# Row transposes moved from the projection into the chunks of a scan

**Trace summary.** One profiled execution on the slowest core, in us unless ns is written; L12 is line 12 of the kernel. 1 busy time (PEld: TensorE's weight loads), 2 busy tenths in 40 slices (PEclk: granted clock), 3 DMA queues, 4 the chain that ended last, 5 costly groups with the idle time before them and its releaser, 6 DMA issues. The chain is left out here.

```text
span 647.0 us, 29616 instructions
## 1 busy us (share of the span) xinstructions
PE 518.0 (80%) x12222; PEld 366.8 (57%) x12222; DVE 466.6 (72%) x1436; ACT 368.8 (57%) x1173; POOL 342.6 (53%) x596
## 2 busy tenths in 40 slices
PE   0399999896458888888888888888786799769996
PEld 0144444343447787787777777777674344355552
DVE  6466888887547888888888888888884457527441
ACT  0344443322436777777777788877674386353432
POOL 1258888766325555555555555555653475402223
PEclk9999999989555555555555555555556899969998
DMA  9101111111840000000000000000005100000112
GB/s 343 70 0 42 41 37 38 41 33 34 178 102 4 1 1 1 1 1 1 1 0 1 1 1 1 0 2 1 0 4 216 65 1 2 0 1 33 67 59 105
DMA packets 9991, 24.68 MB, mean 38 GB/s; under 512 B 1973, under 2 KB 2638, under 8 KB 9678
## 3 DMA queue, kind: packets, MB, share of 16 engines
q1 hardware_dynamic: 9934, 24.01, 12.2%
HBM read 11.42 MB, written 4.19 MB: 24 GB/s over the span
## 5 line engine op out<-in xcount | busy, mean ns | idle before, releaser
L801 PE MATMUL PS<-work 32*32 32x32 f32 x4064 | 84.1, 238 | 40.1 <-DVE work L963 31.9
L801 PEld LDWEIGHTS PS<-work 32*32 32x32 f32 x4064 | 80.3, 152 | 51.5 <-issue 48.6
L1036 POOL TENSOR_TENSOR work<-work,mask 128x256 f32<-128x256 f32 x64 | 46.7, 730 | 91.1 <-DVE work L963 72.2
L790 PE MATMUL PS<-work 64*32 64x64 f32 x2048 | 69.3, 310 | 17.8 <-ACT work L1107 14.5
L790 PEld LDWEIGHTS PS<-work 64*32 64x32 f32 x2048 | 55.6, 164 | 24.7 <-issue 23.2
L813 PE MATMUL PS<-work 32*64 32x32 f32 x2016 | 68.3, 292 | 1.0 <-issue 1.0
L813 PEld LDWEIGHTS PS<-work 32*64 32x64 f32 x2016 | 59.7, 216 | 5.2 <-issue 1.1
L500 PE MATMUL PS<-X,work 128*128 128x512 f32 x128 | 59.1, 606 | 0.1
L1020 POOL TENSOR_TENSOR work<-KP,cst 128x256 f32<-128x256 f32 x64 | 39.2, 612 | 23.9 <-DVE work L925 17.7
L619 POOL TENSOR_TENSOR work<-work 128x512 f32<-128x512 f32 x32 | 43.9, 1372 | 6.7 <-DVE work L562 6.1
L1332 POOL TENSOR_TENSOR TK<-TK 128x512 f32<-128x512 f32 x15 | 18.9, 1278 | 53.2 <-ACT TK L1475 53.2
(11 more groups left out here) (151 smaller groups left out, 1271.1 us busy)
## 6 DMA issues: line engine op xcount, KB each, us to landing
X<-in_x SPq DMA_DIRECT2D x4, 1024.0 KB, 8.0
TK<-KP SPq DMA_DIRECT2D x64, 64.0 KB, 1.9
X<-QP SPq DMA_DIRECT2D x8, 512.0 KB, 9.0
TK<-in_x SPq DMA_DIRECT2D x4, 1024.0 KB, 8.1
out<-TK SPq DMA_DIRECT2D x16, 256.0 KB, 2.2
work<-in_rope SPq DMA_DIRECT2D x2, 512.0 KB, 9.3
cst<-in_consts SPq DMA_DIRECT2D x1, 289.0 KB, 4.9
work<-in_wk SPq DMA_DIRECT2D x1, 256.0 KB, 11.2
```

What stands on the lines that cost most here:

```text
L790: mm = nc.tensor.matmul(PS[HD * a:HD * a + HD, ZB[p], b * ZW:b * ZW + ZW], KT2[p][r:r + 64, k * B + b, :, :].rearrange("p e t -> p (e t)") ...
L801: mm = nc.tensor.matmul(PS[HD * a:HD * a + HD, bank, b * width:b * width + HD], AM[p][HD * a:HD * a + HD, b, part, :, :].rearrange("p e t ...
L1036: nc.gpsimd.tensor_tensor(AM[p].rearrange("p b s e t -> p (b s) e t"), S1[p].unsqueeze(2).broadcast_to([P, 2 * B, E, CS]), mask2.rearrange ...
```

**Starting point.**

| | us |
|---|---|
| median of 3 executions | 648.8 (647.33 to 648.84) |
| profiled execution, its own time | 648.8 |
| its span in the trace | 647.0 |
| VectorE busy | 466.6 (72%) |
| TensorE busy, matmuls | 518.0 (80%) |
| ScalarE, GpSimd busy | 368.8 (57%), 342.6 (53%) |
| GpSimd busy in 90 to 105.25 us, one projection block | 13.47 of 15.25 |
| VectorE busy in the same | 13.01 |
| VectorE busy in 200 to 300 us, scan | 86.58 of 100 |
| starts of z (L922) in two successive chunks | 299.87, 304.89 |

**Reference program.**

```python
XQ, XK, XV = _rope(heads(xn @ q_w.T), L), _rope(heads(xn @ k_w.T), L), heads(xn @ v_w.T)
def step(carry, inp):
    W1c, b1c = carry
    xq, xk, xv, et = inp
    Z1 = xk @ W1c + b1c
    grad = _ln_l2_bwd(Z1, xv - xk, g, bb)
    Attn1 = jnp.tril(xq @ xk.swapaxes(-1, -2))
    b1_bar = b1c - jnp.tril(et) @ grad
    Z1_bar = xq @ W1c - et * Attn1 @ grad + b1_bar
    last_eta = et[..., -1, :, None]
    W1n = W1c - (last_eta * xk).swapaxes(-1, -2) @ grad
    b1n = b1c - (last_eta * grad).sum(-2, keepdims=True)
    return ((W1n, b1n), xq + _ln(Z1_bar, g, bb, EPS_IN))
...
x = x + _L0_conv_ref(_gn(x), ...)      # layer norm, projections, the scan, layer norm, o_w
x = x + _L1_conv_ref(_gn(x), ...)      # 5x5 spatial descriptor, 1x1 convolution, relu
```

**Change tried.**

`turn_rows` goes out of the projection. VectorE's eight unrolled projection bodies become a first one, a hardware loop over blocks 1 to 5, and two last ones. In the scan a new step `rows_of` transposes targets and keys of the next chunk into a double buffer TKH, behind GL; the target product and ScalarE's masked key copies read TKH. `out_var` and `out_turn` move from behind GL to between the centring ZC and the target product TS. The buffers ZQ go from three to two, so `out_rows` waits for the scaling of a chunk one later, and on GpSimd `out_norm` goes ahead of the masks.

```diff
@@ -569,12 +569,6 @@
                                                        pcol("g", j), TT[:, j, ds(i * BLK, BLK)],
                                                        ALU.mult, ALU.add).then_inc(s_ttf, 1)
 
-                def turn_rows(i):
-                    dve.wait_ge(s_ttf, i * J + J)
-                    for s in range(2):
-                        rows = TK[:, :, s, i * BLK:(i + 1) * BLK].rearrange("p e (c t) -> p c e t", t=CS)
-                        nc.vector.transpose(rows, rows)
-
                 def body(i, first):
                     if has(i, 2):
                         dve_center(dve, i + 2)
@@ -586,7 +580,6 @@
                             dve_scale(dve, i + 1)
                     if not first:
                         finish_target(i - 1)
-                        turn_rows(i - 1)
 
                 spread_gn(dve, s_sp)
                 m4 = mask2.rearrange("p (b s m) -> p b s m", b=B, s=2)
@@ -598,14 +591,16 @@
                 dve_center(dve, 1)
                 dve_invert(dve, 0)
                 dve_scale(dve, 0)
-                for i in range(NBLK):
-                    body(i, i == 0)
+                body(0, True)
+                with dve.Fori(1, NBLK - 2) as i:
+                    body(i, False)
+                body(NBLK - 2, False)
+                body(NBLK - 1, False)
                 dve.wait_ge(s_spread, 1)
                 nc.vector.tensor_copy(lrh.rearrange("p (s n) b -> p n s b", n=8),
                                       PS[:, 0, 0:8 * 8 * B].rearrange("p (n s b) -> p n s b", n=8, b=B)
                                       ).then_inc(s_lrh, 1)
                 finish_target(NBLK - 1)
-                turn_rows(NBLK - 1)
 
             @block.gpsimd
             def _(pool):
@@ -692,6 +687,7 @@
         KT2 = [carve(J * B, E, CS) for _ in range(2)]
         QT2 = [carve(J * B, E, CS) for _ in range(2)]
         R = [carve(J, B, HD + 2 * CS) for _ in range(2)]
+        TKH = [carve(2, B, HD) for _ in range(2)]
         KHX = [carve(B, E, HD) for _ in range(2)]
         S1 = [carve(B * 2, CS) for _ in range(2)]
         AM = [carve(B, 2, E, CS) for _ in range(2)]
@@ -699,7 +695,7 @@
         Z1, ZC, PZ, TS, SQ, YL, YC, WX = (carve(B, HD) for _ in range(8))
         YY = carve(2, B, HD)
         GL = [carve(B, HD) for _ in range(2)]
-        ZQ = [carve(B, HD) for _ in range(3)]
+        ZQ = [carve(B, HD) for _ in range(2)]
         SQQ, ZN, ZT = (carve(B, HD) for _ in range(3))
         ss, sz, ssq, sd1 = (carve(B) for _ in range(4))
         vq = [carve(2 * B) for _ in range(2)]
@@ -733,17 +729,13 @@
                        4, ready=s_pre, at=ORDER)
 
         with nc.Block() as block:
-            names = ("init wcopy bcopy kt2 qt2 qr kr khx base qbase corr s1 am z p sq ss sz zc v sd r ts y yp m u u2 "
+            names = ("init wcopy bcopy kt2 qt2 qr kr tkh khx base qbase corr s1 am z p sq ss sz zc v sd r ts y yp m u u2 "
                      "yl c w yc gl upd attn zq sqq ssq sdq rq zn zt ot").split()
             q = {n: sem(f"scan_{n}") for n in names}
 
             def chunk(t, c):
 
                 return t.rearrange("p j (b n) -> p (j b) n", b=B)[:, :, ds(c * CS, CS)]
-
-            def head_rows(s, c):
-
-                return TK[:, :, s, :].rearrange("p e (b n) -> p b e n", b=B)[:, :, :, c * CS:(c + 1) * CS]
 
             def past(c, n):
 
@@ -889,12 +881,21 @@
 
             @block.vector
             def _(dve):
+                def rows_of(c, p):
+
+                    if past(c, 2):
+                        dve.wait_ge(q["khx"], c - 1)
+                    nc.vector.transpose(
+                        TKH[p].rearrange("p s b d -> p (s b d)"),
+                        TK[:, :, :, :].rearrange("p e s (b n) -> p (s b) e n", b=B)[:, :, :, ds(c * CS, CS)]
+                    ).then_inc(q["tkh"], 1)
+
                 def out_rows(c, p):
 
                     dve.wait_ge(q["attn"], c + 1)
-                    if past(c, 3):
-                        dve.wait_ge(q["zn"], c - 2)
-                    nc.vector.tensor_tensor(ZQ[c % 3], PS[:, QB[p], 0:B * HD].rearrange("p (b d) -> p b d", b=B),
+                    if past(c, 2):
+                        dve.wait_ge(q["zn"], c - 1)
+                    nc.vector.tensor_tensor(ZQ[p], PS[:, QB[p], 0:B * HD].rearrange("p (b d) -> p b d", b=B),
                                             Bs[p], ALU.add).then_inc(q["zq"], 1)
 
                 def out_var(c):
@@ -930,10 +931,13 @@
                     dve.wait_ge(q["sz"], c + 1)
                     nc.vector.scalar_tensor_tensor(ZC, bc(sz), -1.0 / HD, Z1, ALU.mult, ALU.add
                                                    ).then_inc(q["zc"], 1)
+                    if past(c, 2):
+                        out_var(c - 2)
+                    if past(c, 4):
+                        out_turn(c - 4)
                     dve.wait_ge(q["sd"], c + 1)
-                    nc.vector.tensor_tensor(
-                        TS.rearrange("p b (e t) -> p b e t", e=E), head_rows(0, c),
-                        sd1.unsqueeze(2).unsqueeze(3).broadcast_to([P, B, E, CS]), ALU.mult).then_inc(q["ts"], 1)
+                    dve.wait_ge(q["tkh"], c + 1)
+                    nc.vector.tensor_tensor(TS, TKH[p][:, 0, :, :], bc(sd1), ALU.mult).then_inc(q["ts"], 1)
                     dve.wait_ge(q["v"], c + 1)
                     if past(c, 3):
                         dve.wait_ge(q["sdq"], c - 2)
@@ -962,13 +966,12 @@
                     dve.wait_ge(q["yc"], c + 1)
                     nc.vector.tensor_tensor(GL[p], WX, YC, ALU.add).then_inc(q["gl"], 1)
 
-                    if past(c, 2):
-                        out_var(c - 2)
-                    if past(c, 4):
-                        out_turn(c - 4)
+                    if not is_last(c):
+                        rows_of(c + 1, 1 - p)
                     if past(c, 1):
                         out_rows(c - 1, 1 - p)
 
+                rows_of(0, 0)
                 for c in range(NC):
                     body(c, c % 2)
                 dve_center(dve, 0)
@@ -1041,7 +1044,7 @@
                 def out_norm(c, p):
                     if past(c, 1):
                         pool.wait_ge(q["zt"], c + 0)
-                    nc.gpsimd.tensor_tensor(ZN, ZQ[c % 3], bc(sdq[1 - p]), ALU.mult).then_inc(q["zn"], 1)
+                    nc.gpsimd.tensor_tensor(ZN, ZQ[p], bc(sdq[1 - p]), ALU.mult).then_inc(q["zn"], 1)
 
                 def body(c, p):
                     if past(c, 1) and not is_last(c):
@@ -1057,10 +1060,10 @@
                     if c == PRE_AT:
                         pre(0)
                     pool.wait_ge(q["gl"], c + 1)
+                    if past(c, 3):
+                        out_norm(c - 3, 1 - p)
                     if not is_last(c):
                         masks(c + 1, 1 - p)
-                    if past(c, 3):
-                        out_norm(c - 3, 1 - p)
                     if not near_end(c):
                         queries(c + 2, p)
 
@@ -1112,12 +1115,10 @@
                                          ACT.Copy).then_inc(q["bcopy"], 1)
 
                 def khx(c, p):
-                    if past(c, 2):
-                        act.wait_ge(q["upd"], c - 1)
+                    act.wait_ge(q["tkh"], c + 1)
                     for e in range(E):
-                        kx = nc.scalar.activation(
-                            KHX[p][:, :, e, :].rearrange("p b (f t) -> p b f t", f=E), head_rows(1, c), ACT.Copy,
-                            scale=upd_mask[:, e:e + 1])
+                        kx = nc.scalar.activation(KHX[p][:, :, e, :], TKH[p][:, 1, :, :], ACT.Copy,
+                                                  scale=upd_mask[:, e:e + 1])
                     kx.then_inc(q["khx"], 1)
 
                 def next_k(c, p):
@@ -1145,7 +1146,7 @@
 
                 def out_square(c, p):
                     act.wait_ge(q["zq"], c + 1)
-                    nc.scalar.activation(SQQ, ZQ[c % 3], ACT.Square).then_inc(q["sqq"], 1)
+                    nc.scalar.activation(SQQ, ZQ[p], ACT.Square).then_inc(q["sqq"], 1)
 
                 def out_sd(c, p):
                     act.wait_ge(q["ssq"], c + 1)
@@ -1245,7 +1246,7 @@
                             sp.dma_start(X[HD * a:HD * a + HD, e, :], QP[r:r + HD, k, :]).then_inc(s_qperm, 16)
                 sp.dma_start(wsm[:, :, :], wo).then_inc(s_wo, 16)
                 sp.wait_ge(s_qperm, 16 * 2 * J * E)
-                sp.wait_ge(q["khx"], NC)
+                sp.wait_ge(q["tkh"], NC)
                 for b in range(B):
                     sp.dma_start(KN[:, :, b * N:(b + 1) * N], xv[:, :, b, :]).then_inc(s_xr[b], 16)
                 sp.wait_ge(q["qbase"], NC)
```

**Predicted.** The prediction took VectorE as the chain inside each of the scan's 64 serial chunks, and GpSimd as limiting the gain in the projection's earlier blocks. It summed 648.8 - 9 + 25 = 665 us, with 80% between 653 and 676.

**Outcome.** Run time went up by 0.89%.

The changed kernel takes 654.88 us (median of 6, 654.17 to 655.19) against 648.93 us before: ratio 1.0089, 95% interval 1.0072 to 1.0106. It is slower by 6 us where 16 us were forecast. The time lies in the range, but the size of the change does not fit: two large terms of opposite sign were both off.

A forecast was written before the change was run, and what follows sets the result against it.

The forecast's parts named there:

- two large terms of opposite sign: Whole kernel: the projection was to get 9 us shorter and the scan 25 us longer.
- The scan was put at +25 us: Scan: a chunk grows by about 0.42 us, some 60 times, plus 25 us.
- a chunk grows by about 0.42 us: Scan: the moved reduction and transpose, starting 0.20 and 0.22 us apart, push VectorE's chain before the target product.
- the prediction's row with 0.43 us of idle time before z: Scan: VectorE still idles 0.43 us before z after three output-path fillers, waiting for TensorE.
- The projection was put at -9 us: Projection: about 12 us back from the removed transposes, less 3 us for the loop, minus 9 us.
- the 3 us charged for the register loop on VectorE: Projection: computing wait values and addresses in registers costs VectorE's loop 3 us, an estimate.
- the gain of a block in GpSimd's loop: Projection: GpSimd idles only 0.63 us at one gap, so each of five blocks gets about 0.5 us shorter.
- the three late blocks: Projection: GpSimd waits up to 3.47 us for VectorE's shuffle, so each of three blocks gives back 2.3 us.
- the end of the stage: Projection: transposes standing alone at its end take 2.37 us; removing them gives 2.4 us.
- The other way that the prediction feared: Scan: a late square root hides both moved operations, leaving only the projection's gain, 638 us; any faster result had chance 0.14.
- the shadow: Scan: VectorE's wait for TensorE between gradient and next z; the new 0.45 us transpose and output sum just fill it.
- One remark of the prediction: Scan: the freed layout of the keys helps ScalarE, which is not on the chain; no size given.

**Why the prediction was half right: the signs held, both sizes were off.**

**The main cause of the slowdown, the move, was named rightly.** The prediction said that the output's variance and transpose, free behind the chunk's gradient GL, would push the chain when placed before the target product, and that the scan would pay more than the projection gives. With this move alone the kernel before went from 649.91 to 668.79 us, +18.9 us. With everything of the change except the move, its ZQ buffers and GpSimd's order it went down to 635.79 us; the buffers and the order are worth 0.3 us (654.59 us without them, 654.88 with them). So the move made the whole of the slowdown, and the rest of the change saves 14 us.

**The scan was put at +25 us and measured +20 us.** The push itself was right: 0.42 us forecast, and in the slower kind of chunk the target product starts 1.92 us behind z instead of 1.50. Of it 0.38 us is left at GL, as the product itself takes 0.24 us there instead of 0.28. The step that failed is "a chunk grows by about 0.42 us", which took the time from GL to the next z as unchanged and read it from one chunk. In the kernel before the chunks alternate, 5.03 and 4.71 us, and so does the time from GL to z, 1.31 and 1.10 us; the prediction's row with 0.43 us of idle time before z belongs to the slower kind, the other idles 0.22 us. In the changed kernel both take 1.10 us. That gives back 0.105 us a chunk on average, which the prediction did not have. Against it stands another term it did not have: GpSimd's copy of the queries runs into PZ, the product behind z, in each chunk and not in each second one, and stretches it from 0.29 to 0.41 us, 0.06 us more on average. In sum 0.38 + 0.06 - 0.105 = 0.33 us a chunk, or 21 us for 63 chunks; 20.0 us was measured, as the few longer chunks grew by other amounts.

**The projection was put at -9 us and measured -14.3 us.** Two steps failed. The first is the 3 us charged for the register loop on VectorE, which no row stood behind. VectorE waits 2.22 us a block for GpSimd there, and with the blocks unrolled again the scan began at 153.36 us instead of 153.49 us and the kernel took 655.96 us. The second is the gain of a block in GpSimd's loop, put at 0.5 us because GpSimd had "one gap" of 0.63 us. There were two, 0.63 and 0.21 us, both closed, and a block went from 15.25 to 14.27 us, 0.98 us less. That the sum over these blocks came near all the same is luck: it counted five blocks where only three starts to starts became shorter, and so has 2.5 us where GpSimd's block 4 (counted from 0) began 2.7 us earlier. Behind it the three late blocks gave 7.9 us instead of 6.9, and the end of the stage 3.0 instead of 2.4. Last, from the stage's end to the first z there were 0.7 us more to be had, told below.

**The other way that the prediction feared did not come about.** It was that the square root which the target product needs comes late enough to hide both moved operations, at 638 us. In the kernel before the root ended at 301.32 us, 0.04 us before the target product started at 301.36; in the changed kernel it ended at 299.83, and the product started at 300.29. VectorE, not the root, set the start, so nothing was hidden.

**The reading by the list of waits was wrong.** The new wait of the output sum for GpSimd shows 11.2 us in the list of waits. With three ZQ buffers and the old order on GpSimd that wait is gone and the kernel takes 654.59 us instead of 654.88 us, as z waits for TensorE until 1.10 us behind GL in any case.

**The new transposes fitted in the shadow, as forecast.** The 256-column transpose takes 0.44 to 0.45 us in the changed kernel (forecast 0.45), and with the output's variance, transpose and sum beside it behind GL the scan was 320.59 us against 320.04. One remark of the prediction was empty: ScalarE's key copies take 409 ns each before and after, so the new layout does not help them.

**What stays open.** Why GL to z alternates in the kernel before was not tried. It goes with TensorE's loop, which holds two chunks: the product for z starts 0.60 us after GL starts in the first chunk of each turn and 0.39 us in the second, and once GL comes later it is 0.40 us in both. In the last four chunks, where TensorE's code stands outside the loop, it is 0.40 us in chunk 60 and 0.39 us in chunk 62 too. That points to the jump back of the loop, hidden once GL comes later; no run unrolled this loop, so it is not shown.

**What to carry to other kernels.**

On a serial chain an operation is free only where its engine waits for another one; look for the idle time before the very instruction that it would precede. There was none here, and each of the two operations cost its distance from start to start (0.19 and 0.23 us) in every chunk. Average a loop's period over several rounds before multiplying: here two chunks in turn took 4.71 and 5.03 us, and the one that was read did not show that the time from GL to z could shrink. A wait in the list is a cost only if the instruction behind it would have started earlier; taking a wait of 11.2 us away changed the time by 0.3 us. The list of waits also misses time that hides in longer instructions: the copy that cost 5.7 us is in no wait. And a useful change can come bundled with a harmful one: without its move this one saved 14 us.

**What the runs showed of the hardware.**

**A GpSimd operation off the chain stretches VectorE's on the chain.** In the changed kernel the product PZ takes 0.29 us alone and 0.41 us when GpSimd's copy began 0.02 us before it, from 298.67 to 298.96; PZ ends at 299.10. The scaled centring takes 0.28 us alone (at 488.77 before) and 0.53 us beside GpSimd's key products, from 299.18 to 299.79, and ends at 299.95. Both end about 0.15 us after the GpSimd operation does, and moving the copy gave 5.7 us. The largest case is one chunk of each kernel, where GpSimd adds two tiles of 128x512: VectorE's scaling of 128x8 takes 1.17 us there (at 457.84 after) instead of 0.17, the product behind it 1.31 instead of 0.29, and the chunk 7.23 us. The reductions between PZ and the centring keep their 0.27 us beside the same GpSimd work, and a sum that VectorE began at 300.57, before GpSimd's operation at 300.72, keeps its 0.29 us. The Trainium skill, page "SBUF — State Buffer", section "Who interferes with whom", states that a VectorE instruction with two inputs in SBUF contends with a GpSimd instruction that reads SBUF, that issue order decides who blocks, and that `tensor_reduce` never contends on trn2. The trace agrees with all three: the stretched operations began behind GpSimd's and ended behind it, the one that began first was not stretched, and neither were the reductions.

**TensorE's clock carried over into the scan.** The four matmuls that fill the state at the scan's start took 1.20 us before, after 6.53 us of idle time and at a granted clock of 0.50 (1.2 GHz) in 163.6 to 165.3 us. In the changed kernel they took 0.68 us, after 2.16 us of idle time and at a granted clock of 1.00 (2.4 GHz) in 150.0 to 151.1 us. Most of the 0.7 us between the stage's end and the first z is this. Afterwards the clock is 0.50 in both scans.
